# Initial pass of an edge scan: three row buffers instead of two, the feature product on GpSimd, and VectorE's long scan moved beside it

**Profile.** One profiled execution on the slowest core, in us unless ns is written; L12 is line 12 of the kernel. 1 busy time (PEld: TensorE's weight loads), 2 busy tenths in 40 slices (PEclk: granted clock), 3 DMA queues, 4 the chain that ended last, 5 costly groups with the idle time before them and its releaser, 6 DMA issues. The chain is left out here.

```text
span 14712.4 us, 86651 instructions
## 1 busy us (share of the span) xinstructions
PE 2636.8 (18%) x17725; PEld 1928.0 (13%) x17725; DVE 7049.7 (48%) x10087; ACT 4615.9 (31%) x5307; POOL 9931.6 (68%) x10069
## 2 busy tenths in 40 slices
PE   7688888700000000100000100000100000000000
PEld 3366666600000000100000100000100000000000
DVE  8666666689544444444444444444444444211112
ACT  7655555544222222222222222222222222111111
POOL 2277777700477777677777677777677776677776
PEclk9966766655555555555555555555555555555555
DMA  8033333388333333233333233332233332111111
GB/s 315 20 105 104 105 104 105 102 298 309 122 94 95 92 95 92 71 93 96 93 94 93 69 95 93 96 94 90 72 95 93 96 93 85 36 42 40 40 42 37
DMA packets 687000, 1471.85 MB, mean 100 GB/s; under 512 B 312628, under 2 KB 397300, under 8 KB 672228
## 3 DMA queue, kind: packets, MB, share of 16 engines
q1 hardware_dynamic: 275206, 694.30, 14.1%
q0 software_dynamic: 347104, 503.20, 13.1%
q10 hardware_dynamic: 64638, 273.82, 4.6%
HBM read 925.19 MB, written 545.37 MB: 100 GB/s over the span
## 5 line engine op out<-in xcount | busy, mean ns | idle before, releaser
L1440 POOL DMA_INDIRECT arena<-node_rows,di x6272 | 6020.0, 960 | 2028.7 <-issue 2000.3
L1527 DVE SCALAR_TENSOR_TENSOR arena<-ea,arena 128x1120 f32<-128x1120 f32 x224 | 298.9, 1335 | 3965.4 <-DMA arena<-node_rows,di 3965.4
L901 POOL DMA_INDIRECT edge_rows_by_src<-rows_pl,pos_pl x1568 | 1771.0, 1129 | 512.2 <-issue 477.6
L1440 POOL DMA_INDIRECT arena<-source_rows,pair_i x1568 | 1483.2, 946 | 544.1 <-issue 499.4
L1578 DVE TENSOR_TENSOR_SCAN v<-banks,v 128x1421 f32<-128x1421 f32 (+1 forms) x280 | 869.7, 3106 | 1457.4 <-ACT v L1462 1449.7
L1674 PE MATMUL banks<-ident,vc 128*49 128x128 f32 x6 | 2.5, 420 | 8251.9 <-DVE diag L1690 8251.9
L1472 ACT ACTIVATE banks<-d 128x28 f32<-128x28 f32 x224 | 44.3, 198 | 4284.4 <-DVE d L1558 4284.4
L1674 PEld LDWEIGHTS banks<-ident,vc 128*49 128x49 f32 x6 | 0.9, 157 | 8253.5 <-issue 8253.5
L1484 ACT COPY so<-v 128x1372 f32<-128x1372 f32 (+1 forms) x280 | 759.9, 2714 | 181.4 <-DVE v L1578 181.4
L1533 DVE TENSOR_TENSOR_SCAN banks<-banks,qi 128x1392 f32<-128x1392 f32 x224 | 686.7, 3065 | 7.7
L1655 POOL DMA_INDIRECT fx<-state_rows,fix_i x6 | 5.7, 950 | 970.8 <-POOLq L1591 864.9
(11 more groups left out here) (354 smaller groups left out, 12307.4 us busy)
## 6 DMA issues: line engine op xcount, KB each, us to landing
state_rows<-so ACTq DMA_DIRECT2D x336, 700.0 KB, 3.3
arena<-fill_rows SPq DMA_DIRECT2D x280, 672.0 KB, 6.1
ea<-edge_attr_by_src SPq DMA_DIRECT2D x224, 560.0 KB
arena<-node_rows,di POOLq DMA_INDIRECT x6272
arena<-edge_rows_by_src SPq DMA_DIRECT2D x28, 2408.0 KB, 8.1
er<-edge_rows_by_src SPq DMA_DIRECT2D x28, 2408.0 KB, 8.1
dst_fill_rows<-zeros_cn SPq DMA_DIRECT2D x56, 1134.0 KB
new_d_pl<-dst_fill_rows SPq DMA_DIRECT2D x196, 324.0 KB, 3.2
```

The lines of the kernel that those rows point to most:

```text
L901: nc.gpsimd.indirect_dma_start(out=wide, out_offset=bass.IndirectOffsetOnAxis(ap=pos[q][:, j:j + 1], axis=0), in_=rows[q][:, j, :], in_off ...
L1440: nc.gpsimd.indirect_dma_start(out=out, out_offset=None, in_=src, in_offset=bass.IndirectOffsetOnAxis(ap=idx, axis=0)).then_inc(m["g_lande ...
L1527: nc.vector.scalar_tensor_tensor(gh[:, :, 0:RBF], ea[h][:, :, 0:RBF], 0.1, gh[:, :, 0:RBF], ALU.mult, ALU.add).then_inc(m["rows_used"][h], 1)
```

**Starting point.**

- median of 3 runs: 14637.18 us (14614.86 to 14642.17)
- profiled execution's own time: 14714.18 us
- span of the profile: 14712.4 us
- VectorE busy in the span: 7049.7 us (48%)
- ScalarE busy: 4615.9 us (31%)
- GpSimd busy: 9931.6 us (68%)
- TensorE busy: 2636.8 us (18%)
- DMA over the span: 1471.85 MB, mean 100 GB/s

**Computes.**

```python
gate = jax.nn.silu(edge_attr @ F1W + F1b) @ F2W + F2b
ei = emb[atom_z[src]]
ej = emb[atom_z[dst]]
gate = gate + (ei * (ej @ adapt)).sum(-1, keepdims=True)
cw = jnp.where(distances < CUT, 0.5 * (jnp.cos(jnp.pi * distances / CUT) + 1.0), 0.0)
mj = node_mult[dst]
msg = gate * h[dst] * (cw * mj)[:, None]
agg = jax.ops.segment_sum(msg, src, num_segments=N)
tot = jnp.clip(jax.ops.segment_sum(mj, src, num_segments=N), 1e-08, None)
h = _ln(h + agg / tot[:, None], gn, bn)
```

**Patch.** The rows from HBM, the kept attributes and the shifted keys get a third buffer (`er3`, `ea3`, `di3`, `k13`), counted by the tile's number modulo three; the loop is unrolled over six tiles. GpSimd gets a program of its own that multiplies the features by the score. VectorE reads the next tile's flags first, then does this tile's scores, then the long scan of the tile before (`sums`), and then the add of this tile (`values`), which waits for GpSimd's product. ScalarE copies the flags twice: once for the short scan (32 columns, one buffer `cq`) and once for the long one (49 columns, two buffers `cv`), one tile further ahead. The old functions of ScalarE and VectorE that the new ones replace are left out of the diff here, as far as they stand in the listing above.

```diff
@@ -1233,163 +1233,220 @@
...
+            er_in, er_used, ea_ready, ea_sent, flags_ready = (ring(n, 3) for n in (
+                "er_in", "er_used", "ea_ready", "ea_sent", "flags_ready"))
+            fill_in, qi_ready, sc_ok, t1_ok, cv_ready, v_done, so_ready, so_sent = (ring(n, 2) for n in (
+                "fill_in", "qi_ready", "sc_ok", "t1_ok", "cv_ready", "v_done", "so_ready", "so_sent"))
+            cq_ready, q_done, chain, hold = (ring(n, 1)[0] for n in ("cq_ready", "q_done", "chain", "hold"))
+            er3 = [*er, sb("er2", [P, TC, WROW], F32, ctx)[:, :, :]]
+            ea3 = [*ea, sb("ea2", [P, TC, RBF], F32, ctx)]
+            di3 = [*di, sb("di2", [P, TC], I32, ctx)]
+            k13 = [*k1, sb("k12", [P, TC + 1], F32, ctx)]
+            CQW, CVW = GF * (TC + 1), (H + 1) * (TC + 1)
+            cq = psum[:, 0:CQW].rearrange("p (f t) -> p f t", f=GF)
+            cv = [psum[:, b * 512:b * 512 + CVW].rearrange("p (f t) -> p f t", f=H + 1) for b in (2, 5)]
...
+            SIX = 6
+            LOOPS = (NT - 2) // SIX
+            assert SIX * LOOPS + 2 == NT
+
+            class Tile:
+
+
+                def __init__(self, i, j):
+                    self.k = SIX * i + j
+                    self.h, self.b = j % 2, j % 3
+                    self.n = (SIX // 2) * i + j // 2 + 1
+                    self.m = (SIX // 3) * i + j // 3 + 1
+
             block = ctx.enter_context(nc.Block())
...
+                def load(t):
+                    sp.wait_ge(er_used[t.b], t.m)
+                    sp.wait_ge(ea_ready[t.b], t.m)
+                    sp.dma_start(er3[t.b], er_v[:, bass.ds(t.k * TC, TC), :]).then_inc(er_in[t.b], 16)
+                    sp.wait_ge(qi_ready[t.h], t.n)
+                    sp.dma_start(pf_all[:, 2 + t.h, :], fill_v[:, bass.ds(t.k * (TC * H), TC * H)]
+                                 ).then_inc(fill_in[t.h], 16)
+
+                with sp.Fori(0, LOOPS) as i:
+                    for j in range(SIX):
+                        load(Tile(i, j))
+                for j in range(2):
+                    load(Tile(LOOPS, j))
+
+            @block.gpsimd
+            def _(pool):
+                def weigh(t):
+
+                    prod = pf_all[:, t.h, :].rearrange("p (t f) -> p t f", f=H)
+                    pool.wait_ge(sc_ok[t.h], t.n + 1)
+                    nc.gpsimd.tensor_tensor(
+                        prod, er3[t.b][:, :, C_HC:C_G], sc[t.h][:, :].unsqueeze(2).broadcast_to([P, TC, H]), ALU.mult
+                    ).then_inc(t1_ok[t.h], 1)
+
+                with pool.Fori(0, LOOPS) as i:
+                    for j in range(SIX):
+                        weigh(Tile(i, j))
+                for j in range(2):
+                    weigh(Tile(LOOPS, j))
 
+                def keep(t):
...
+                def spread_v(t):
+
+                    act.wait_ge(flags_ready[t.b], t.m)
+                    act.wait_ge(v_done[t.h], t.n)
+                    nc.scalar.sem_inc(hold, 1)
+                    nc.scalar.copy(cv[t.h], flags(t.k, 1).unsqueeze(1).broadcast_to([P, H + 1, TC + 1])
+                                   ).then_inc(cv_ready[t.h], 1)
+
+                def spread_q(t):
+
+                    act.wait_ge(flags_ready[t.b], t.m)
+                    act.wait_ge(q_done, t.k + 1)
+                    nc.scalar.sem_inc(hold, 1)
+                    nc.scalar.copy(cq, flags(t.k, 1).unsqueeze(1).broadcast_to([P, GF, TC + 1])
+                                   ).then_inc(cq_ready, 1)
+                    act.wait_ge(fill_in[t.h], 16 * t.n)
+                    act.wait_ge(sc_ok[t.h], t.n)
+                    nc.scalar.copy(qi[t.h][:, 0:GF, 1:TC + 1],
+                                   pf_all[:, 2 + t.h, :].rearrange("p (t f) -> p f t", f=H)[:, 0:GF, :]
+                                   ).then_inc(qi_ready[t.h], 1)
+
...
+                keep(Tile(0, 0))
+                spread_q(Tile(0, 0))
+                keep(Tile(0, 1))
+                spread_v(Tile(0, 0))
+                spread_q(Tile(0, 1))
+                with act.Fori(0, LOOPS) as i:
+                    for j in range(SIX):
+                        now, ahead = (Tile(i, x) if x < SIX else Tile(i + 1, x - SIX) for x in (j + 1, j + 2))
+                        keep(ahead)
+                        spread_v(now)
+                        spread_q(ahead)
+                        store(Tile(i, j))
+                spread_v(Tile(LOOPS, 1))
+                for j in range(2):
+                    store(Tile(LOOPS, j))
...
+                def scores(c, t):
+
+                    h, q_ = t.h, qi[t.h]
                     prod = pf_all[:, h, :].rearrange("p (t f) -> p t f", f=H)
-                    dve.wait_ge(qi_ready[h], n + 1)
-                    c.link(nc.vector.tensor_copy(qi[h][:, 0:GF, 0], qc[:, 0:GF]))
-                    dve.wait_ge(cf_ready[h], n)
-                    c.link(nc.vector.tensor_tensor_scan(flat(qi[h][:, 0:GF, :]), flat(cs_ps[h][:, 0:GF, :]),
-                                                        flat(qi[h][:, 0:GF, :]), 0.0, ALU.mult, ALU.add))
-                    nc.vector.tensor_copy(qc[:, 0:GF], qi[h][:, 0:GF, TC])
+                    dve.wait_ge(qi_ready[h], t.n + 1)
+                    c.link(nc.vector.tensor_copy(q_[:, 0:GF, 0], qc[:, 0:GF]))
+                    dve.wait_ge(cq_ready, t.k + 1)
+                    nc.vector.tensor_tensor_scan(flat(q_[:, 0:GF, :]), flat(cq), flat(q_[:, 0:GF, :]), 0.0,
+                                                 ALU.mult, ALU.add).then_inc(q_done, 1)
+                    dve.wait_ge(q_done, t.k + 2)
+                    nc.vector.tensor_copy(qc[:, 0:GF], q_[:, 0:GF, TC])
                     c.link(nc.vector.tensor_tensor(
-                        prod[:, :, 0:GF], qi[h][:, 0:GF, 1:TC + 1].rearrange("p f t -> p t f"),
-                        er[h][:, :, C_MULT + 1:C_HC], ALU.mult))
+                        prod[:, :, 0:GF], q_[:, 0:GF, 1:TC + 1].rearrange("p f t -> p t f"),
+                        er3[t.b][:, :, C_MULT + 1:C_HC], ALU.mult))
                     nc.vector.tensor_reduce(sc[h][:, :], prod[:, :, 0:GF], AX, ALU.add).then_inc(sc_ok[h], 1)
-
-                def sums(c, i, h):
-
-                    n = i + 1
-                    row = er[h]
+                    dve.wait_ge(sc_ok[h], t.n + 1)
+
+                def values(c, t):
+
+                    h, v_ = t.h, v[t.h]
                     prod = pf_all[:, h, :].rearrange("p (t f) -> p t f", f=H)
-                    dve.wait_ge(sc_ok[h], n + 1)
-                    c.link(nc.vector.tensor_tensor(
-                        prod, row[:, :, C_HC:C_G], sc[h][:, :].unsqueeze(2).broadcast_to([P, TC, H]), ALU.mult))
-                    dve.wait_ge(so_ready[h], n)
-                    c.link(nc.vector.tensor_copy(v[h][:, H, 1:TC + 1], row[:, :, C_MULT]))
-                    c.link(nc.vector.tensor_copy(v[h][:, :, 0], vc[:, :]))
+                    dve.wait_ge(so_ready[h], t.n)
+                    nc.vector.sem_inc(hold, 1)
+                    c.link(nc.vector.tensor_copy(v_[:, H, 1:TC + 1], logm[:, bass.ds(t.k * TC, TC)]))
+                    dve.wait_ge(t1_ok[h], t.n)
                     nc.vector.tensor_tensor(
-                        v[h][:, 0:H, 1:TC + 1], prod.rearrange("p t f -> p f t"),
-                        row[:, :, C_G:WROW].rearrange("p t f -> p f t"), ALU.add).then_inc(er_used[h], 1)
-                    dve.wait_ge(er_used[h], n + 1)
-                    nc.vector.tensor_tensor_scan(flat(v[h][:, :, :]), flat(cs_ps[h][:, :, :]),
-                                                 flat(v[h][:, :, :]), 0.0, ALU.mult, ALU.add
-                                                 ).then_inc(v_done[h], 1)
-                    dve.wait_ge(v_done[h], n + 1)
-                    c.link(nc.vector.tensor_copy(vc[:, :], v[h][:, :, TC]))
-
-                flags_of(Chain(dve, chain), 0, 0)
-                with dve.Fori(0, PAIRS - 1) as i:
-                    c = Chain(dve, chain, i * per + 1)
-                    scores(c, i, 0)
-                    flags_of(c, i, 1)
-                    sums(c, i, 0)
-                    scores(c, i, 1)
-                    flags_of(c, i + 1, 0)
-                    sums(c, i, 1)
+                        v_[:, 0:H, 1:TC + 1], prod.rearrange("p t f -> p f t"),
+                        er3[t.b][:, :, C_G:WROW].rearrange("p t f -> p f t"), ALU.add).then_inc(er_used[t.b], 1)
+                    dve.wait_ge(er_used[t.b], t.m + 1)
+
+                def sums(c, t):
+
+                    h, v_ = t.h, v[t.h]
+                    c.link(nc.vector.tensor_copy(v_[:, :, 0], vc[:, :]))
+                    dve.wait_ge(cv_ready[h], t.n)
+                    nc.vector.tensor_tensor_scan(flat(v_[:, :, :]), flat(cv[h]), flat(v_[:, :, :]), 0.0,
+                                                 ALU.mult, ALU.add).then_inc(v_done[h], 1)
+                    dve.wait_ge(v_done[h], t.n + 1)
+                    c.link(nc.vector.tensor_copy(vc[:, :], v_[:, :, TC]))
+
```

(83 more changed lines are left out.)

**Forecast.** The prediction took VectorE, busy 95.9 us of every 100, to bound the initial pass. 1.6 us x 56 tiles = 88 us off 14637 gave 14549 us, a little more if DMA queues: 14556 us, range 14530 to 14622.

**Outcome.** New time over old: 0.9955, so close to no change.

The changed kernel took 14574.52 us (median of 5 runs, 14564.27 to 14583.04), against 14642.17 us (14614.86 to 14647.86) for the kernel before, measured beside it. The ratio is 0.9955, with a 95% interval of 0.9944 to 0.9966: faster by 0.45%, or some 66 us.

What follows compares the result with a forecast made beforehand.

Steps and rivals of the forecast that it cites:

- The main cause: Initial pass, where VectorE sets the pace: taking the product off it saves 1.55 us a tile, about 1.6 with handover.
- The rival: Follow-up's theory, initial pass: third buffer, lookahead and fewer loop ends bring the gain; time stays near 14575 us; no chance given.
- GpSimd's product under the long scan: Each initial-pass tile: GpSimd's product takes 2.5 to 3.5 us, under VectorE's 3.12 us scan and three small copies, about 4 us.
- The Trainium skill's factor of two: GpSimd's product: two-input elementwise work is about twice as slow there as on VectorE, an estimate of 3.1 us.
- ScalarE's extra flag copy: Each initial-pass tile: one more ScalarE copy, 928 elements, about 0.9 us; ScalarE stays under 9 us of a 12.8 us tile.
- Nothing is added to VectorE but a bare wait: VectorE in the initial pass: the change adds only a wait for its own score, with no cost counted.
- The sum: Whole kernel: 14637 us less 88 us gives 14549 us, a little more if DMA queues up.
- the whole 88 us: Initial pass: about 1.6 us a tile off VectorE, times 56 tiles.
- the 7 us of allowance: Added to the sum's 14549 us for DMA that might queue up, giving the forecast 14556 us.
- DMA as the thing that might eat the gain: Initial-pass loads: same traffic in less time, 348 GB/s at a share of 0.95, so part of the gain may be lost.
- The strongest way to a slower kernel: VectorE's scan blocked or outlasted by GpSimd's product: net 1.5 us more a tile, about 14720 us; slower by over 0.2%: 0.07.

**Why the prediction was right in direction and range, and where it was off.**

**The main cause: right.** The prediction said that VectorE sets the pace of the initial pass and that the change takes a product of 1.55 us a tile off it. It forecast 14556 us from a base of 14637, 81 us less. Measured, the kernel went from 14642.2 to 14574.5 us (ratio 0.9955, 0.9944 to 0.9966), some 66 us less. With the product put back on VectorE and all else of the change kept, the kernel took 14636.8 us against 14619.1 us for the kernel before beside it, a ratio of 1.0011: the gain was gone, and a tile took 14.66 instead of 13.06 us, 1.60 us more, which is the term as the prediction had it (1.6 us with its handover). The rival, that deeper buffers and the unrolled loop bring the gain, is ruled out by the same run. The cause of the gain is thus the product's time taken off VectorE.

**GpSimd's product under the long scan: right.** The estimate was 2.5 to 3.5 us under a cover of 4 us; it took 2.45 us, just under the low edge, and 1.5 us of cover are left. The other figure, scaled by the element from GpSimd's 128-wide iota (0.23 us), was 2.4 us; that it came so close is luck, as nothing ties the two operations together. The Trainium skill's factor of two ("GPSIMD Engine Reference", "Engine selection") gave an estimate of 3.1 us; here the factor was 2.45/1.55 = 1.6, and the measurement decides. ScalarE's extra flag copy, put at 0.9 us, took 0.94 us, and ScalarE was busy 60% of the pass.

**"Nothing is added to VectorE but a bare wait": this step failed.** The sum took the whole 88 us as gain and gave 14549 us, and some 66 to 70 us came. The new order has costs of its own: with the product on VectorE in both, a tile takes 14.66 us in the new order and 14.38 in the old, 0.28 us or 16 us in all. The largest part goes with a spare semaphore increment that the diff puts ahead of VectorE's copy of the 28 weights, and that the prediction left out: with it taken out, and the copy reading the row buffer instead of `logm`, the idle time of 0.19 us or more before that copy fell to 0.04 us and a tile from 13.06 to 12.89 us, 0.17 us less. No run changes the increment alone. The wait that the prediction named was priced at nothing: where it stands, from the start of the reduce to the next instruction is some 0.1 us longer (1.12 us against 1.00), though no run takes that wait out alone. Smaller shifts make up the rest, in both directions: the loop of six tiles has fewer ends, the flag instructions follow each other less closely. The deeper pipeline takes some 4 us more to fill and drain: the first long scan comes 32.4 us after the first load instead of 24.1, since it now stands behind the second tile's scores, and part of that comes back at the end, where the last two tiles are short. Together 88 - 16 - 4 = 68 us, against 69.8 us in the trace of the pass. The forecast itself, 81 us less, came nearer than the sum by luck: the 7 us of allowance in it stood for DMA that might queue up, which it did not.

**DMA as the thing that might eat the gain: did not happen.** The forecast was a share of 0.95 at 348 GB/s; it became 0.91 at 339 GB/s, since the tile is longer, 13.06 us, than the 12.8 us assumed. Loads do land later, 10.7 us after issue instead of 8.1, but VectorE waited for none of them in the steady state. Before, with two buffers, a load landed 1.1 us or less ahead of its use, in several tiles less than 0.1 us, and once VectorE waited 0.3 us for it; whether two buffers would have held at the new pace was not tried.

**The strongest way to a slower kernel: half real.** It was that VectorE can't run the scan while GpSimd reads. The scan can: 3119 ns with and without GpSimd beside it. But a small copy of VectorE, issued behind the product's start, can't. With the product alone moved to GpSimd, and the next tile's flag copies left beside it, one copy of 28 elements took 2.40 us instead of 0.18 in 55 of the 56 tiles, and the kernel was slower than before (14656.1 us, ratio 1.0027). With the changed kernel's weight copy issued just behind the product's start, it took 2.37 us and the kernel 14659.6 us, ratio 1.0033. So the gain needs both parts of the change: the product on GpSimd and the order that sets a scan, and no copy, beside it. The Trainium skill ("SBUF — State Buffer", "Who interferes with whom") says that a VectorE instruction with at most one input from SBUF, outside the two-port modes (in which VectorE also uses the pair of SBUF ports that it shares with GpSimd), does not contend with GpSimd, while copies whose operands allow it can enter such a mode, and then one of the two blocks entirely. The traces agree with both: the scan has its second input in PSUM and was not held (3119 ns), and the copies were held to the product's end (2.37 and 2.40 us). No run here separates the place of the operands from the kind of instruction.

**What to carry to other kernels.**

When work is handed to GpSimd beside a saturated VectorE, choose what VectorE runs meanwhile by kind and not only by length: here a 3.12 us scan with one input in PSUM ran unhindered beside a 2.45 us product, while a 0.18 us copy was held for all of it. Look for such holds in the mean duration of small instructions, as a held copy is booked as busy and not as idle. And count the bookkeeping of a new order, single semaphore increments too: the increment's 0.17 us a tile, with the copy's source changed along with it, was an eighth of the 1.32 us a tile that the change brought.

**What the runs showed that was not expected.**

- A held VectorE copy counts as busy. With the product alone moved, the held copy of 28 elements has a mean of 2.32 to 2.40 us, with VectorE's idle time before it at 0.0. Busy shares alone would have hidden the loss.
- The hold depends on a tenth of a microsecond. In the changed kernel it occurs once, at the start of the pass, where the second tile's flag copies stand beside the first product. A copy of 28 elements that started 0.01 us after the product's recorded start took its usual 0.18 us (`srcf`); the next one, of the same size and 0.10 us after it, was held for 2.43 us (`logm`). With the product alone moved, a one-element copy at 0.02 us took its usual 0.15 us and the 28-element copy at 0.09 us was held; there the size differs too.

```profile
2971.49 2.50 POOL L1295 TENSOR_TENSOR arena<-arena,sc 128x1344 f32<-128x1344 f32 x1 [25.96 <-DVE sc L1403]
2971.50 0.18 DVE L1382 COPY srcf<-er 128x28 f32<-128x28 f32 x1
2971.59 2.43 DVE L1383 COPY logm<-er 128x28 f32<-128x28 f32 x1
```

- GpSimd's product took 2.44 to 2.45 us whether a scan ran or a copy stood waiting beside it, and 2.50 us once, for the pass's first tile. No trace shows it held.
